# A ring of seven gather buffers in place of four in a graph network's convolution layers

**Profiler page.** The page is one execution under the profiler, slowest core; times in us unless marked ns, Lnnn a source line. Parts: engine busy times, 40 slices in busy tenths (PEclk is TensorE's granted clock), DMA queues, the critical chain, the costliest instruction groups (busy, mean ns, idle before and its releaser), DMA issues. The chain is left out here.

```text
span 6102.4 us, 98222 instructions
## 1 busy us (share of the span) xinstructions
PE 4707.5 (77%) x30022; PEld 2982.6 (49%) x30022; DVE 3523.9 (58%) x11940; ACT 1319.1 (22%) x2738; POOL 4494.7 (74%) x3602
## 2 busy tenths in 40 slices
PE   3777677777777777777774879998589997699995
PEld 2555455555555555555553534444344444344443
DVE  4787778877777878878774823233422233323334
ACT  0122223333333333333332510000100001000002
POOL 2788878888888788888885457776577775677776
PEclk7999999999988998999887989999799999799997
DMA  8566667767777777777776868776577876478785
GB/s 309 101 112 114 113 118 133 126 125 135 131 135 139 135 145 131 145 134 142 137 142 153 252 219 278 264 268 229 162 243 253 285 255 223 157 256 281 262 272 154
DMA packets 754253, 1123.84 MB, mean 184 GB/s; under 512 B 110383, under 2 KB 636848, under 8 KB 729597
## 3 DMA queue, kind: packets, MB, share of 16 engines
q0 software_dynamic: 321856, 316.86, 30.8%
q1 hardware_dynamic: 272628, 609.56, 30.7%
q10 hardware_dynamic: 159306, 191.59, 9.2%
HBM read 821.75 MB, written 295.91 MB: 183 GB/s over the span
## 5 line engine op out<-in xcount | busy, mean ns | idle before, releaser
L891 POOL DMA_INDIRECT sums<-total,target x1568 | 2531.1, 1614 | 564.3 <-issue 332.2
L1321 POOL DMA_INDIRECT c_rows<-t_table,src_all x1896 | 1823.2, 962 | 748.9 <-issue 613.2
L1476 PE MATMUL c_dense<-c_a_part,c_t_part 128*128 128x512 bf16 x7938 | 1769.8, 383 | 28.8 <-DMA c_t_part<-t_table 28.8
L784 PE MATMUL ps_a<-key_at,low_at 128*128 128x448 bf16 x4346 | 947.9, 364 | 608.3 <-ACT a_out L841 407.2
L1476 PEld LDWEIGHTS c_dense<-c_a_part,c_t_part 128*128 128x128 bf16 x7938 | 775.2, 99 | 965.0 <-issue 87.5
L784 PEld LDWEIGHTS ps_a<-key_at,low_at 128*128 128x128 bf16 x4346 | 408.6, 104 | 1090.3 <-issue 586.3
L1360 DVE TENSOR_TENSOR acc<-acc,c_dense 128x512 f32<-128x512 f32 x189 | 129.9, 688 | 1298.1 <-PE c_dense L1476 1298.1
L713 DVE TENSOR_SCALAR key_at<-iota_k,key_all 128x784 bf16<-128x784 f16 x2173 | 825.4, 436 | 0.0
L753 PE MATMUL ps_rows<-mixed_w,mixed 128*128 128x128 f32 x3136 | 653.3, 292 | 177.6 <-DVE pick L672 177.6
L841 ACT ACTIVATE a_out<-ps_a 128x448 bf16<-128x448 f32 (+1 forms) x1152 | 509.9, 494 | 988.8 <-PE ps_a L784 987.9
L710 DVE TENSOR_TENSOR low_at<-iota_b,low_all 128x384 bf16<-128x384 bf16 (+3 forms) x679 | 394.9, 582 | 445.6 <-PE ps_a L784 257.5
(11 more groups left out here) (180 smaller groups left out, 3478.6 us busy)
## 6 DMA issues: line engine op xcount, KB each, us to landing
c_a_part<-a_matrix SPq DMA_DIRECT2D x189, 1792.0 KB
a_matrix<-a_out ACTq DMA_DIRECT2D x72, 1568.0 KB, 6.6
index_b<-index SPq DMA_DIRECT2D x196, 512.0 KB
mixed<-in_attrT SPq DMA_DIRECT2D x196, 256.0 KB
c_rows<-t_table,src_all POOLq DMA_INDIRECT x1896
c_t_part<-t_table SPq DMA_DIRECT2D x21, 1344.0 KB, 14.8
part<-sums SPq DMA_DIRECT2D x100, 258.0 KB, 5.9
sums<-total,target POOLq DMA_INDIRECT x1568
```

Source lines behind the costliest of these rows:

```text
L784: last = nc.tensor.matmul(ps_a[g][:, :, :].rearrange("p a w -> p (a w)"), low_at[:, j % 2, q, :], key_at[:, j % 2, q, bank[0] * plan.part: ...
L891: pool.indirect_dma_start(sums[k], bass.IndirectOffsetOnAxis(ap=target[:, b, q:q + 1], axis=0), total[:, b, q, :], None, compute_op=ALU.ad ...
L1321: pool.indirect_dma_start(rows[:, m % RING, q, :], None, t_tables[layer % 2], bass.IndirectOffsetOnAxis(ap=src_all[:, at], axis=0)).then_i ...
L1476: last = nc.tensor.matmul(ps_d[U % 2][:, :].rearrange("f (k d) -> f k d", d=NODES_A), t_part[:, G % 2, h, piece * FEATURES:(piece + 1) * F ...
```

**Starting point.**

| what | before |
|---|---|
| time, median of 3 runs (lowest to highest) | 6086.06 us (6079.39 to 6090.39) |
| profiled execution: time / span in the trace | 6104.22 us / 6102.4 us |
| GpSimd busy, share of the span | 4494.7 us, 74% |
| TensorE products busy | 4707.5 us, 77% |
| VectorE busy | 3523.9 us, 58% |
| row gathers of the convolutions | 1896, 1823.2 us busy, 962 ns each |
| chain that ended last, largest part | gathers at L1321, 22% of the span |
| mean granted TensorE clock | 0.911 |

**Task.**

```python
x = _layernorm(x + _L0_gnn_ref(x, edge_index, edge_attr_64, ...))   # edge MLP, segment mean, node MLP
x = _layernorm(x + _L1_gnn_ref(x, edge_index, ...))

def _L1_gnn_ref(x, ...):
    src, dst = edges and one loop per node
    deg = jax.ops.segment_sum(ones, dst, num_segments=n)
    norm = deg[src] ** -0.5 * deg[dst] ** -0.5
    h = relu(x @ lin0_w + lin0_b)
    for l in range(3):
        hw = h @ conv_w[l]
        agg = jax.ops.segment_sum(hw[src] * norm[:, None], dst, num_segments=n) + conv_b[l]
        h = relu((agg - bn_mean[l]) * rsqrt(bn_var[l] + 1e-5) * bn_gamma[l] + bn_beta[l])
    return h @ lin1_w + lin1_b
```

**Patch.**

`RING` goes from 4 to 7: `rows` has seven buffers of a super-tile's gathered rows, and seven semaphores `rows_in`. The padded number of super-tiles becomes a multiple of 14; it is 196 with both. Three tiles that only the early stages read are allocated with them, and in `convolve` the last layer's `x1_bias`, `y` and `res` use the memory of `left`, `g_rows` and `hs_c`, which the other layers use.

```diff
--- before.py
+++ after.py
@@ -42,7 +42,7 @@
 EARLY = 4
 DEEP = 4
 SLOTS = 25
-RING = 4
+RING = 7
 NODES_A = 8
 STRIDE_A = 1024
 BATCH = 4
@@ -60,7 +60,7 @@
 
     chunks = -(-(nodes + 1 + WINDOW) // CHUNK)
     supers = -(-edges // EDGES)
-    return chunks * CHUNK, supers + -supers % RING
+    return chunks * CHUNK, supers + -supers % (2 * RING)
 
 
 class Plan:
@@ -167,13 +167,11 @@
 
         ident = sb("ident", [P, P])
         ones = sb("ones", [P, P])
-        triangle = sb("triangle", [P, P])
         iota_w = sb("iota_w", [P, WINDOW])
 
         part_node = sb("part_node", [P, 3])
         spare = sb("spare", [P, 1])
         eps = sb("eps", [P, 1])
-        w1x = sb("w1x", [P, FEATURES])
         w1b = sb("w1b", [P, FEATURES])
         w2x = sb("w2x", [P, FEATURES])
         w2g = sb("w2g", [P, FEATURES])
@@ -183,7 +181,6 @@
         conv = sb("conv", [P, LAYERS, FEATURES])
         w1g = sb("w1g", [P, FEATURES])
         b1g_r = sb("b1g_r", [P, FEATURES])
-        b1a_r = sb("b1a_r", [P, FEATURES])
         b1b_r = sb("b1b_r", [P, FEATURES])
         b2b_r = sb("b2b_r", [P, FEATURES])
         lin1b_r = sb("lin1b_r", [P, FEATURES])
@@ -207,6 +204,8 @@
                 t[name] = early.enter_context(nc.sbuf_tensor(name, shape, dt))
 
             sb_early("degree", [P, NP])
+            for name in ("triangle", "w1x", "b1a_r"):
+                sb_early(name, [P, P])
             sb_early("key_all", [P, plan.columns])
             sb_early("low_all", [P, plan.columns], BF16)
             sb_early("iota_b", [P, P], BF16)
@@ -1249,7 +1248,9 @@
         dinv = sb("dinv", [P, 2, CHUNK])
         t_c, h_c, hs_c, g_rows = sb("t_c", [P, CHUNK]), sb("h_c", [P, CHUNK]), sb("hs_c", [P, CHUNK]), sb("g_rows", spread)
         left, pieces = sb("left", spread), sb("pieces", [P, QUARTERS, PIECES, FEATURES], BF16)
-        x1, x1_bias, res, y = sb("x1", [P, 2] + spread[1:]), sb("x1_bias", spread), sb("res", spread), sb("y", spread)
+
+        x1, x1_bias, y = sb("x1", [P, 2] + spread[1:]), left, g_rows
+        res = hs_c[:, :].rearrange("p (q n) -> p q n", q=QUARTERS)
         stats, moments, dev, inv, shift = norm_tiles(sb)
         ps = [ctx.enter_context(nc.psum_tensor(f"c_ps{b}", [P, WINDOW], F32)) for b in range(2)]
         ps_d = [ctx.enter_context(nc.psum_tensor(f"c_dense{b}", [P, CHUNK], F32)) for b in range(2)]
```

**Predicted.** GpSimd's row gathers were taken to bound the three layers steadily. Gains of 40 us at the ends of layers one and two, plus 8 and 2 us, sum to 50 us: 6036 us, within 6018 to 6060.

**Effect.** New time over old: 0.992, so faster.

| what | before | after |
|---|---|---|
| time, median (lowest to highest) | 6085.48 us (6079.39 to 6090.39), 4 runs | 6039.32 us (6031.51 to 6044.73), 4 runs |
| ratio to before, 95% interval | | 0.992 [0.9908, 0.9933] |
| profiled execution: time / span in the trace | 6104.22 / 6102.4 us | 6039.46 / 6037.7 us |
| GpSimd's waits for a free gather buffer | 80.8 us, 26 times | 5.4 us, 8 times |
| TensorE's waits for gathered rows | 257.0 us, 47 times | 189.9 us, 35 times |

A forecast was written before the change was run, and what follows sets the result against it.

The forecast's parts named there:

- gathers cost the same, only waits for a buffer can go: Convolution layers: three more buffers change no gather's cost and no TensorE work, removing only GpSimd's buffer waits, 80.8 us.
- 80.8 us of waits are not 80.8 us of gain: Near the end of layers one and two, TensorE sets the pace, so removing most waits gains nothing at once.
- about 20 us per layer, not 32, as the round between TensorE and VectorE takes over: Last eight super-tiles of layers one and two: row waits go, six 11 us rounds remain; about 20 us per layer.
- 8 us from the start of layer one, 2 us for layer two: Layer one: 9.4 us of GpSimd's waits come earlier, before a GpSimd-bound stretch, counted as 8 us; layer two, 2 us.
- nothing in the last layer: Layer three: only 0.3 us of GpSimd's buffer waits lie there, so it gains nothing.
- The way to the other side, late loads of counts and table pieces,: Last units, layers one and two: gathers delay these loads, TensorE waits, gain and some 10 us more lost; 6106 us (slower: 0.03).

**Why the prediction was right, and where its terms were off.**

The prediction was 6036 us, 50 us of gain; measured were 6039.3 us and 46.2 us, ratio 0.992 [0.9908, 0.9933]. The mechanism was right. That the number came so close is in part luck, as two terms were off in opposite directions.

**Main cause.** With four gather buffers, GpSimd had to stop for TensorE near the end of layers one and two, where every unit of dense products is followed by a projection and TensorE needs 17 us per super-tile against 10 us of gathers. Behind the last unit the gathers set the pace, and TensorE waited 31.8 us for rows in layer one; from 4321.7 to 4395.4 us the chain that ended last holds nothing but gathers and the landing of the last one. With seven buffers GpSimd works ahead through the slow stretch, and no row is waited for there: from the first projection behind the last unit to the layer's last took 85.5 us before and 63.1 us after. Layer one fell from 868.8 to 839.9 us, layer two from 860.1 to 838.9 us. With the new memory layout but only four buffers filled the ratio was 0.9992 [0.9978, 1.0006]; with the depth limited to four for the last 19 super-tiles of each layer alone, layer two went back to 860.2 us and layer one to 858.0 us, ratio 0.998; with it limited to four for the first 60 alone, the layers took 845.4 and 839.1 us, ratio 0.9925. So the depth near the end of a layer is shown to be the main cause.

**The step "gathers cost the same, only waits for a buffer can go".** Right. 1896 gathers took 1823.2 us before and 1828.8 us after; the waits fell from 80.8 to 5.4 us. The steady part of a layer is less one-sided than the prediction has it, with GpSimd as the bound: up to 4308 us, layer one before shows only 28.5 us of TensorE waiting for rows.

**The step "80.8 us of waits are not 80.8 us of gain".** Right: 75.4 us of them went, and 47 us of gain came. GpSimd's wait for the finished table at the end of layers one and two grew from 54.9 to 72.7 us in all. The gathers took 5.6 us longer, and the gaps between them ("issue") grew by as much. A part of TensorE's waiting moved from rows (257.0 to 189.9 us) to VectorE (103.1 to 132.3 us).

**The term "about 20 us per layer, not 32, as the round between TensorE and VectorE takes over".** The direction was right, the size too small: measured 22.3 us in layer one and 22.9 us in layer two (85.2 to 62.4 us), 45.2 us in place of 40. It was read from two rounds of the kernel before (11.4 and 11.1 us), of which the second still held a 1.9 us wait for rows; six rounds after took 63.1 us, 10.5 us each on average. ScalarE's store issue and activation are links of that round too, which the prediction left out. The limit itself is borne out by depth: with five buffers the two layers took 851.9 and 848.9 us, with six 840.7 and 840.1, with seven 839.9 and 838.9. The sixth buffer's 10 us still counts, the seventh's doesn't: GpSimd's wait for the table behind the last gather of layer one was 27.5, 27.8 and 26.9 us with four, five and six buffers, and 36.7 us with seven. The prediction speaks of eight super-tiles without units; the trace has 240 small products behind the last unit, 24 to a super-tile, so ten super-tiles. The six rounds are the same either way.

**The term "8 us from the start of layer one, 2 us for layer two".** This one was mis-sized, too large. Up to the first projection behind the last unit, layer one gained 6.9 us and layer two lost 1.3 us, 5.6 us in place of 10. With the early part held at four buffers, layer one lost 5.5 us and layer two 0.2 us against seven throughout. The early buffers are worth 10.8 us in layer one when the late part is held at four, and 5.5 us when it is not; no run tells why. The two terms cancel: layers one and two gained 50.1 us together, against 50 forecast.

**The term "nothing in the last layer".** Layer three took 821.0 us before, 824.1 us after, and 818.4 to 823.5 us in the other kernels: no effect beyond this scatter. GpSimd is stopped for a buffer there only once before, for 0.3 us.

**The way to the other side, late loads of counts and table pieces,** did not occur. The gathers that moved into the slow stretch raised the mean DMA share there from 0.63 to 0.70 (layer one), and TensorE's only wait for a table piece is the 28.8 us at the first layer's start, as before; none for counts shows.

What stays open: whether the round between the engines can be shortened. Building the one-hot matrices later, for the last eight super-tiles, left the layers at 840.1 and 838.2 us, since it took one set of 1.4 us out of the round and put another in.

**What to carry to other kernels.**

Wait time of the producer for a full ring is worth only what the consumer lacks later: find the stretch where the consumer is slow (here 17 us per item against 10) and the one behind it where it starves (31.8 us), and size the ring by how many items of stock it can use up there; further buffers bring nothing once another round sets the pace (here beyond six). The gains of two head starts, each measured alone, must not be added (here 10.8 and 23.4 us gave 28.9 us together). And before a difference of two single traces is explained, cut both at the same events: here 17.6 of 64.7 us lay in stages with the same work, and the kernels with four filled buffers in either layout took the same time (ratio 0.9992).

**What the runs showed of the hardware.**

Most gathers ran at one pace whatever the ring: 0.95 us and 0.30 us of issue each, with four buffers as with seven (means of 962 and 965 ns). The bar of a gather is not its transfer. The last gather of layer one before began at 4392.80 us and shows 0.94 us; its rows had landed 2.62 us after it began, by the chain of waits. The Trainium skill, page "Perfetto Trace Analysis", section "DMA Instruction — SWDGE (GPSIMD)", says that the profiler's end of such an instruction is the end of descriptor generation and not of the data's movement; this trace agrees, 0.94 against 2.62 us.

The first gather after the 27 to 37 us wait for the table took 1.59 to 1.61 us in place of 0.95 us, in every kernel and in both layers; no run here tells why.

TensorE's 24 sums of a super-tile took 1.04 us where it had idled 2 us, and 1.75 us where it had idled 9 us for rows. Timeline of the kernel before:

```profile
4354.23 1.04 PE L1464 MATMUL c_ps<-c_pick,c_rows 128*128 128x192 bf16 x24 [2.16 <-DMA c_rows<-t_table,src_all]
4364.05 1.75 PE L1464 MATMUL c_ps<-c_pick,c_rows 128*128 128x192 bf16 x24 [8.79 <-DMA c_rows<-t_table,src_all]
```

The granted clock was 1.00 (2.4 GHz) from 4354 to 4356 us and 0.50 (1.2 GHz) from 4363 to 4366 us. With the row waits gone, its mean over the last super-tiles of layer one rose from 0.68 to 0.81, and of layer two from 0.68 to 0.74. That explains little of the gain: nearly all projections of these stretches took 2.06 to 2.08 us in both kernels, and of the slow sums behind the last unit of layer one only the last (1.63 us) is on the chain that ended last.
